# A graph attention and mixture-of-experts kernel: every other span keeps the features it gathers for the second pass

### What is the reference?

```python
f = layernorm(x)
z = (f @ W_s.T)[src] + (f @ W_t.T)[dst]
e = leaky_relu(z, 0.2) @ W_attn.T                     # one number per edge
e_exp = exp(e - segment_max(e, src)[src])
alpha = e_exp / segment_sum(e_exp, src)[src]          # softmax over the edges of one source
agg = segment_sum(f[src] * alpha[:, None], dst)
x = x + agg @ W_fc.T + b_fc
x = x + moe(layernorm(x))     # router, the best 2 of 6 experts, three layers of 256 each
```

### What was edited?

The two rows of a node lie next to each other in the table. Of each step the first span goes as before: projection row in pass one, feature row in pass two. For the second span pass one gathers both rows as one row of 2,064 bytes, and SyncE stores the feature half of each pair of tiles (256 KB) in a new table in the order of the edges. A ring buffer of such a tile is free again when its store has landed too. Pass two loads these features with one plain DMA of 1.5 MB per stretch. As the stored rows lack the reciprocal, it is looked up: a row of the source's low seven bits is loaded to all partitions (393 KB per stretch), VectorE compares it with the partition number, TensorE multiplies each tile of that with the table of reciprocals (128 by 98) and VectorE picks one of the 98 by the high bits, tile by tile. The hidden layer of the router gives its PSUM bank to the lookup, and weights of the experts are loaded at the start of pass two instead of in pass one. Some semaphores are merged, with the same order.

```diff
+    lo_flat = nc.dram_tensor("lo_flat", [cols * P], BF16, kind="Internal").ap()
+    kept_rows = nc.dram_tensor("kept_rows", [steps * PARTS * P, TILES * D], F32, kind="Internal").ap()
     e_flat = nc.dram_tensor("e_flat", [all_windows * WIN], F32, kind="Internal").ap()
+    pair_rows = node_table.rearrange("(n t) c -> n (t c)", t=2)
...
+    def by_span(t):
+
+        return t[:, :].rearrange("p (s h k) -> p s h k", h=2, k=SPAN_SLOTS)
...
+                    sp.wait_ge(flag_ok, 10)
+                    sp.dma_start(nat(lo_flat), lo_b[:, :, :]).then_inc(rows_out, 16)
+                    sp.wait_ge(rows_out, 32)
...
+                    dve.tensor_scalar(dst_nat[:, :, :], src_nat[:, :, :], P - 1, None, ALU.bitwise_and).then_inc(flag_ok, 1)
+                    dve.wait_ge(flag_ok, 9)
+                    dve.tensor_copy(lo_b[:, :, :], dst_nat[:, :, :]).then_inc(flag_ok, 1)
...
+                    dve.tensor_scalar(by_span(idx_ps)[:, :, 0, :], by_span(src_all)[:, :, 0, :], 2.0, None, ALU.mult)
+                    dve.tensor_copy(by_span(idx_ps)[:, :, 1, :], by_span(src_all)[:, :, 1, :])
...
-            ps_rows = [tile(f"ps_rows{r}", [P, FW], F32, s) for r in range(ring)]
+            ps_rows = [tile(f"ps_rows{r}", [P, 2, 2 * FW], F32, s) for r in range(ring // 2)]
+            kept_stored = [sem(f"sc_kept_stored{r}", s) for r in range(ring // 2)]
...
+                    def keep_rows(g, pairs):
+
+                        for pair in pairs:
+                            q = SPAN_SLOTS + 2 * pair
+                            part, k = divmod(2 * pair, TILES)
+                            hold(sp, gathered[q % ring // 2], 32 * (STEP_SLOTS // ring * g + q // ring + 1))
+                            sp.dma_start(kept_rows[bass.ds((PARTS * g + part) * P, P), k * D:(k + 2) * D],
+                                         ps_rows[q % ring // 2][:, :, FW:FW + D]).then_inc(kept_stored[q % ring // 2], 16)
+
                     def step(g, first):
                         for h in range(2):
+                            if h == 1 and not first:
+                                keep_rows(g - 1, range(ring // 2, TILES))
...
+                        keep_rows(g, range(ring // 2))
...
+                    keep_rows(steps - 1, range(ring // 2, TILES))
+                    for r in range(ring // 2):
+                        sp.wait_ge(kept_stored[r], 32 * steps)
...
-                            gp.indirect_dma_start(ps_rows[r][:, :], None, node_table,
+                            if q % 2 == 0 and q >= SPAN_SLOTS + ring:
+                                hold(gp, kept_stored[r // 2], 16 * (2 * g + 1))
+                            if q % 2 == 0 and q < ring and not first:
+                                hold(gp, kept_stored[r // 2], 32 * g)
+                            gp.indirect_dma_start(ps_rows[r // 2][:, q % 2, 0:(h + 1) * FW], None, pair_rows if h else node_table,
                                                   bass.IndirectOffsetOnAxis(ap=idx[h][:, k:k + 1], axis=0)).then_inc(gathered[r // 2], 16)
...
-                            pe.matmul(pt_rows[r][:, 0:FW], ident[:, :], ps_rows[q % ring][:, :],
+                            pe.matmul(pt_rows[r][:, 0:FW], ident[:, :], ps_rows[q % ring // 2][:, q % 2, 0:FW],
...
-                    dve.tensor_scalar(idx_ps[:, :], idx_ps[:, :], 1.0, None, ALU.add)
+                    dve.tensor_scalar(by_span(idx_ps)[:, :, 0, :], by_span(idx_ps)[:, :, 0, :], 1.0, None, ALU.add)
+                    dve.wait_ge(terms_ok, 2)
+                    dve.tensor_copy(recips[:, :].unsqueeze(2), node_terms[:, :, 1:2])
...
+            def load_kept(sp, g, j):
+
+                u, q = QUARTERS * g + PARTS + j, PARTS + j
+                sp.dma_start(f_rows[q][:, :, 0:D], kept_rows[bass.ds((PARTS * g + j) * P, P), :].rearrange("p (k c) -> p k c", c=D)
+                             ).then_inc(gathered[q], 16)
+                sp.dma_start(lo_row[j][:, :], lo_flat[bass.ds(STRETCH * u, STRETCH)].partition_broadcast(P)).then_inc(gathered[q], 16)
+
+            def stretch_lo(dve, g, j):
+
+                dve.wait_ge(gathered[PARTS + j], 32 * (g + 1))
+                dve.tensor_tensor(lo_turned[:, :], lo_row[j][:, :], own_lo.to_broadcast([P, STRETCH]), ALU.is_equal).then_inc(lo_ok, 1)
+
+            def stretch_look(pe, g, j):
+                n = PARTS * g + j
+
+                pe.wait_ge(lo_ok, n + 2)
+                if not isinstance(n, int) or n > 0:
+                    pe.wait_ge(found_ok, n)
+                for k in range(TILES):
+                    last = pe.matmul(look_bank[k // LOOKS][:, k % LOOKS * blocks:(k % LOOKS + 1) * blocks],
+                                     lo_turned[:, k * P:(k + 1) * P], recips[:, :], start=True, stop=True)
+                last.then_inc(look_ok, 1)
+
+            def stretch_found(dve, g, j):
+                n, u = PARTS * g + j, QUARTERS * g + PARTS + j
+                dve.wait_ge(look_ok, n + 1)
+                for k in range(TILES):
+                    last = dve.scalar_tensor_tensor(unused[:, k, :], iota[:, 0:blocks], src_hi[:, bass.ds(TILES * u + k, 1)],
+                                                    look_bank[k // LOOKS][:, k % LOOKS * blocks:(k % LOOKS + 1) * blocks],
+                                                    ALU.is_equal, ALU.mult, accum_out=found[j][:, k:k + 1])
+                last.then_inc(found_ok, 1)
+
             def stretch_alpha(dve, g, q):
                 u = QUARTERS * g + q
-                dve.wait_ge(gathered[q], 16 * TILES * (g + 1))
-                dve.tensor_tensor(alpha[q][:, :].unsqueeze(2), e_all[:, bass.ds(TILES * u, TILES)].unsqueeze(2), f_rows[q][:, :, D + 1:FW],
+                if q < PARTS:
+                    dve.wait_ge(gathered[q], 16 * TILES * (g + 1))
+                    of_src = f_rows[q][:, :, D + 1:FW]
+                else:
+                    dve.wait_ge(found_ok, PARTS * g + q - PARTS + 1)
+                    of_src = found[q - PARTS][:, :].unsqueeze(2)
+                dve.tensor_tensor(alpha[q][:, :].unsqueeze(2), e_all[:, bass.ds(TILES * u, TILES)].unsqueeze(2), of_src,
                                   ALU.mult).then_inc(alpha_ok, 1)
...
                 pe.wait_ge(hot_ok, 2 * u + half + 1)
+                if q >= PARTS and half == 0:
+                    pe.wait_ge(gathered[q], 32 * (g + 1))
...
-                if not isinstance(g, int) or g < steps - 1:
+                if q < PARTS and (not isinstance(g, int) or g < steps - 1):
                     next_idx(act, g + 1, q)
...
                             stretch_store(sp, g, 2)
+                            if not isinstance(g, int) or g < steps - 1:
+                                load_kept(sp, g + 1, 0)
                             if not isinstance(g, int) or g > 1:
                                 store_batch(sp, g - 2)
                             stretch_store(sp, g, 3)
+                            if not isinstance(g, int) or g < steps - 1:
+                                load_kept(sp, g + 1, 1)
...
-                            for q in range(QUARTERS):
+                            for q in range(PARTS):
                                 stretch_gather(gp, g, q)
-                                if q == QUARTERS - 1 and (not isinstance(g, int) or g >= LATE):
+                                if q == PARTS - 1 and (not isinstance(g, int) or g >= LATE):
                                     scatter(gp, g - LATE)
...
+                                stretch_look(pe, g, 0)
                                 stretch_add(pe, g, 0, 0)
                                 stretch_add(pe, g, 0, 1)
                             if route:
...
                                 hidden(pe, g - 2)
                             if more:
                                 stretch_add(pe, g, 1, 1)
+                                stretch_look(pe, g, 1)
...
                             if more:
+                                stretch_lo(dve, g, 0)
                                 stretch_alpha(dve, g, 0)
                                 stretch_hot(dve, g, 0, 0)
                             if route:
                                 normal(dve, g - 2)
                             if more:
                                 stretch_hot(dve, g, 0, 1)
+                                stretch_found(dve, g, 0)
+                                stretch_lo(dve, g, 1)
                                 stretch_alpha(dve, g, 1)
                                 stretch_hot(dve, g, 1, 0)
                                 stretch_hot(dve, g, 1, 1)
...
                             if route:
                                 route_shares(dve, g - 2)
                             if more:
+                                stretch_found(dve, g, 1)
                                 stretch_alpha(dve, g, 3)
                                 stretch_hot(dve, g, 3, 0)
```

More of the change, by code:

```diff
@@ L83, in gat_moe @@
     with root:
-        iota_i = tile("iota_i", [P, P], I32)
         iota = tile("iota", [P, P])
```

(84 more changed lines are left out.)

55 lines of the change are left out of this document (25 added, 30 removed).

### What did one profiled run look like?

One profiled execution on the slowest core, in us unless ns is written; L12 is line 12 of the kernel. 1 busy time (PEld: TensorE's weight loads), 2 busy tenths in 40 slices (PEclk: granted clock), 3 DMA queues, 4 the chain that ended last, 5 costly groups with the idle time before them and its releaser, 6 DMA issues. The chain is left out here.

```text
span 5188.1 us, 78139 instructions
## 1 busy us (share of the span) xinstructions
PE 3940.4 (76%) x20175; PEld 3410.4 (66%) x20175; DVE 2673.2 (52%) x8780; ACT 1099.1 (21%) x3667; POOL 3397.7 (65%) x3509
## 2 busy tenths in 40 slices
PE   6889999999999999964655555555555555489999
PEld 5768888888888888753444444444444444389999
DVE  4346666666666666642333334333433333367776
ACT  3422222222222222210111111111111111134444
POOL 0057777777777777747777777777777777334444
PEclk9989999999999999986777777777777777689999
DMA  5665555555555555454555555555555555422221
GB/s 182 231 204 161 150 152 159 150 151 156 156 151 158 152 151 155 142 67 113 131 132 131 128 130 135 130 132 131 131 130 131 130 130 131 70 59 70 71 71 57
DMA packets 364947, 688.13 MB, mean 133 GB/s; under 512 B 105767, under 2 KB 219278, under 8 KB 364624
## 3 DMA queue, kind: packets, MB, share of 16 engines
q0 software_dynamic: 169536, 461.08, 36.5%
q1 hardware_dynamic: 165378, 184.80, 11.3%
q10 hardware_dynamic: 29966, 41.47, 2.3%
HBM read 577.07 MB, written 111.82 MB: 133 GB/s over the span
## 5 line engine op out<-in xcount | busy, mean ns | idle before, releaser
L565 POOL DMA_INDIRECT ps_rows<-node_table,sc_idx x1584 | 1497.6, 945 | 770.1 <-issue 403.7
L1268 POOL DMA_INDIRECT f_rows<-node_table,mx_idx x1584 | 1521.0, 960 | 548.5 <-issue 482.2
L1301 PE MATMUL agg_bank<-f_rows,alpha_hot 128*128 128x256 f32 x3168 | 1018.3, 491 | 965.0 <-DVE alpha_hot L1291 964.7
L1301 PEld LDWEIGHTS agg_bank<-f_rows,alpha_hot 128*128 128x128 f32 x3168 | 788.2, 255 | 1167.3 <-DVE alpha_hot L1291 738.6
L619 PE MATMUL pt_rows<-ps_rows,ident 128*128 128x258 f32 x3168 | 975.5, 390 | 123.8 <-DMA ps_rows<-node_table,sc_idx 123.3
L696 DVE SCALAR_TENSOR_TENSOR sc_unused<-pt_rows,w_sign 128x258 f32<-128x258 f32 x1584 | 649.8, 424 | 733.7 <-PE pt_rows L619 732.7
L615 PE MATMUL pt_rows<-pt_block,one_hot 128*128 128x258 f32 x3168 | 978.4, 391 | 2.4 <-DVE one_hot L766 1.3
L619 PEld LDWEIGHTS pt_rows<-ps_rows,ident 128*128 128x128 f32 x3168 | 602.0, 193 | 251.4 <-DMA ps_rows<-node_table,sc_idx 163.9
L615 PEld LDWEIGHTS pt_rows<-pt_block,one_hot 128*128 128x128 f32 x3168 | 573.3, 194 | 68.0 <-issue 2.2
L1274 DVE TENSOR_TENSOR alpha<-e_all,f_rows 128x12 f32<-128x12 f32 x132 | 23.8, 180 | 1096.4 <-DMA f_rows<-node_table,mx_idx 1096.4
L580 PEld LDWEIGHTS node_sums<-hi_hot,lo_hot 128*128 128x128 f32 x3168 | 435.8, 192 | 33.4 <-issue 4.7
(11 more groups left out here) (232 smaller groups left out, 3930.0 us busy)
## 6 DMA issues: line engine op xcount, KB each, us to landing
sc_dst_row<-local_flat SPq DMA_DIRECT2D x66, 768.0 KB
ps_rows<-node_table,sc_idx POOLq DMA_INDIRECT x1584
f_rows<-node_table,mx_idx POOLq DMA_INDIRECT x1584, 2.8
node_table<-proj ACTq DMA_DIRECT2D x98, 258.0 KB, 2.4
tokens<-tok SPq DMA_DIRECT2D x32, 771.0 KB, 6.0
pt_block<-pt_table SPq DMA_DIRECT2D x132, 129.0 KB
agg_table<-agg SPq DMA_DIRECT2D x132, 128.0 KB, 2.0
pt_table<-pt_out ACTq DMA_DIRECT2D x98, 129.0 KB
```

Of the source, the lines that this page charges most:

```text
L565: gp.indirect_dma_start(ps_rows[r][:, :], None, node_table, bass.IndirectOffsetOnAxis(ap=idx[h][:, k:k + 1], axis=0)).then_inc(gathered[r ...
L1268: gp.indirect_dma_start(f_rows[q][:, k, :], None, node_table, bass.IndirectOffsetOnAxis(ap=idx[q][:, k:k + 1], axis=0)).then_inc(gathered[ ...
L1301: last = pe.matmul(agg_bank[q % 2][:, 0:D], alpha_hot[q][:, k, :], f_rows[q][:, k, 0:D], start=k == 0, stop=k == TILES - 1 and isinstance( ...
```

### What were the times without the change?

| | before |
|---|---|
| median of 3 runs | 5199.85 us (5195.7 to 5200.57) |
| profiled execution | 5189.8 us, span 5188.1 us |
| busy over the span | PE 3940.4 us (76%), PEld 66%, DVE 2673.2 us (52%), ACT 21%, POOL 3397.7 us (65%) |
| DMA | 688.13 MB, 133 GB/s over the span |
| pass one gathers, L565 (POOL) | 1584, 1497.6 us busy, 945 ns each |
| pass two gathers, L1268 (POOL) | 1584, 1521.0 us busy, 960 ns each |

### Did it help?

Run time went up by 3.2%.

The changed kernel takes 5361.97 us (median of 4 runs, 5359.02 to 5368.17), the kernel before 5198.02 us (4 runs). The ratio is 1.0317, with a 95% interval of 1.0299 to 1.0335: slower by 3.2%. The forecast was 4735 us.

The account below looks back on a forecast made before the run. The prediction took GpSimd's gathers to bound pass two. From 5200 us it took 560 for pass two, added 115 for pass one and took 20 more for the clock: 4735 us, range 4530 to 4950.

Parts of the forecast that it names:

- GpSimd's gathers bound pass two, and halving them frees it: Pass two: GpSimd's gathers and scatters take 64 us a step; with 24 gathers its issue falls to 34 us.
- A step of pass two takes 47 us, a gain of 560 us: Pass two: TensorE becomes longest, VectorE has 36 us and waits for kept rows; 17 us less in each of 33 steps.
- The DMA engines get to 0.92 in pass one and TensorE waits a little, 3.5 us a step: Pass one: added reads and stores load the DMA engines, late gathers and ring buffers make TensorE wait; 115 us in all.
- The strongest way to a slower end: Full queues hold every ring buffer until its store lands: pass one 80 us a step, about 5350 us; chance of slower 0.05.
- A faster clock for a busier TensorE, 20 us: Pass two: a busier TensorE gets a faster granted clock, which gives back 20 us more.

### Why was the prediction wrong?

The main error lies in pass two. It lost half of its gathers and was to get 560 us shorter; it got 110 us shorter (2012 instead of 2121 us), above all because VectorE's longer loop had to load its code anew at each of 29 branches back. With only that loop written out, the same operations in the same order, pass two was 261 us shorter and the kernel took 5086.83 us, 1.9% less than the kernel before instead of 3.2% more. The second error lies in pass one, which was to lose 115 us and lost 262 (1982 to 2244 us). There the added bytes, one half read and the other stored, cost about 190 us when both come together, and the order in which transfers are issued at least 71 us.

- **GpSimd's gathers bound pass two, and halving them frees it.** Right. GpSimd's busy time fell by 761 us, and the engine then waited mostly for others. The gathers of pass one, half of them now of two rows, cost GpSimd 946 ns on average where they had cost 945.
- **A step of pass two takes 47 us, a gain of 560 us.** Wrong, and the step with the largest error: a step took 61 us (2012 over 33). The forecast added busy times and a wait for the kept rows, put the loading of code at nothing, and never asked whether the loop still fits. Counted in the compiled programs, with the accumulator reads that the trace shows, VectorE's loop went from 202 to 279 instructions. 29 times its first comparison started after idle time that no semaphore explains, 5.0 to 11.9 us each and 240.5 us in all, and each time two packets of instructions had begun 2 to 4 us earlier. With the 24 picks a step put as 10 wider operations the loop has 223 instructions, that idle time was 9.0 us, the instruction packets fell from 187 to 40, and the pass was 228 us shorter, although VectorE did more work. Written out, with no branch back, the idle time was gone. The Trainium skill, Runtime: NRT & Kernel Launch, Instruction fetch mechanics, states that engines other than TensorE keep two pages of 256 instructions and that a taken branch to a target outside them waits for a fetch by DMA; the trace agrees, with about 8 us (240.5 over 29) per branch. By those figures 279 instructions can reach into a third page. That page calls fetching in straight order mostly hidden, and the written out loop, with no such wait left, agrees too.
- **The remaining 6 us a step.** Even written out a step took 53 us (1750 over 33), not 47, which is 189 us of the missing 450. VectorE was busy for 32 us of it (304.0 of 500 us) where the forecast had 36, and waited for about 21 where it had 11. It waited 6.8 us a step for the router's logits, 4.6 for the ranks and 6.9 for the loads of a batch of nodes (74.8, 51.0 and 76.0 us in 11 steps). Before the change only the wait for the ranks shows (47.5 us in 9 steps, 3000 to 3600 us); VectorE stood waiting for gathered rows instead. No run took these waits away, so this part is read from the trace, not tested.
- **The DMA engines get to 0.92 in pass one and TensorE waits a little, 3.5 us a step.** The cause was right, the size and the path were not: 262 us instead of 115. Over a step the share came to 0.74 and not 0.92. The forecast did expect the second span to fill the engines for a while, but priced that at 3.5 us; the share reached 0.96 there against 0.52 in the first. Without the stores pass one was 1983 us long, with stores and short gathers 1993 us, and with both additions, after three stores a step had been moved behind the loads, 2173. So about 190 us come only when both additions come together, and neither costs more than 11 us alone. The forecast let TensorE wait for late gathered rows. In the changed kernel it waited 1.3 us for them in 600, and 92.3 us for VectorE, which waited for a late load. With three stores moved it waited 69 us in 600 for gathered rows, where the kernel before has 35 (1000 to 1600 us).
- **The order of the issues.** Not in the forecast at all. SyncE issues the stores of the kept rows and the next span's loads in one program order, and six stores that wait for gathers stood ahead of a load whose own condition had long been met; it was issued at least 9 us late and VectorE waited 10.6 us a step. With three of the six moved behind it pass one lost 71 us. VectorE then still waited about 6 us a step for that load, behind the other three; moving all six was not tried, so part of the 190 us may be order too.
- **The strongest way to a slower end was full queues with every ring buffer held until its store has landed.** It named 5350 us, pass one at 80 us a step and pass two giving back 15. The total came out by luck: pass one took 68 us a step, and pass two gave back 3.3. The holds were a part of it, as GpSimd waited 58.2 us in 600 for stores. They weren't enough by themselves: with stores and holds in place and short gathers it waited 4 us, and pass one was 11 us longer than before. The larger miss lay in pass two, of whose code this way said nothing.
- **A faster clock for a busier TensorE, 20 us.** In pass two the granted clock rose from 0.76 to 0.80, and in pass one it fell from 0.99 to 0.92: once a step TensorE stood still for about 10 us, and the clock fell there to 0.50 (1520 to 1525 us), the lower of its two levels. The mean over the kernel is 0.878 in both. What the clock gave back or cost was not measured by itself.

### What carries over to other kernels?

When work is added to an engine's loop, count its instructions as well as its microseconds: a loop of 279 instructions fetched code at each branch back, 8 us each time on average, and longer behind large loads. Read DMA shares by span and not by pass, since a share of 0.74 was a span at 0.52 and one at 0.96. And when stores that wait for data join a queue of issues, put the loads that others wait for ahead of them.

### What did the runs show of the hardware that was not expected?

Code loads share the DMA engines with data: VectorE stood for up to 11.9 us, with the engines busy to 0.90 over that time, until two packets of instructions had come through; with the engines busy to 0.21 it stood for 5.0 us. And two additions of about 3.1 MB a step each, the one read and the other written, cost 1 and 11 us alone but 191 us together (pass one took 1983, 1993 and 2173 us against 1982; the last two with three stores a step still ahead of a load).
